# Interleaving the layer-norm units of x and loading adj between the loads of x, in a two-pass graph layer kernel

### Which function is being tuned?

```python
h = jnp.maximum(_layernorm(x, axis=-1), 0.0)
u = par_u[0] * par_u[1] * (diag_u[:, None] * h[:2048] @ W_u) + h[:2048]
i = par_i[0] * par_i[1] * (diag_i[:, None] * h[2048:] @ W_i) + h[2048:]
e = jnp.concatenate([u, i], axis=0)
g = adj @ (adj.T @ e)
out = _layernorm(g) * ln_gamma + ln_beta + h
return x + out
```

### What was edited?

- The steps of the five units are interleaved on VectorE and ScalarE: the next unit's mean and centring run ahead of the square sum and the scaling of the one before.
- The normed rows go to five scratch banks of the set (ego_rows) and not to e_sb, and the other scratch lies in rest_kept.
- The rest groups of panel 0 are loaded into the last eight blocks of the set that panel 2 fills first, and those of panel 1 into rest. Their copies to rest_kept wait for all of e.
- The loads of adj begin between the loads of x. The first set of panel 2 waits for all readers of the scratch and of panel 0's rest groups.
- GpSimd adds the normed rows to x after its copies for panel 0, and beta after those for panel 1; the loads of gamma and beta are issued in panel 1.
- The diagonals are loaded as ten rows of 512 numbers, scaled there, turned by four small TensorE transposes and copied to their columns by ScalarE.
- VectorE repeats t of panel 0 after five of its transposes and not after eight. In panel 0 TensorE's order of sum_t, turn_ego and times_W is another.

```diff
+            if p == 0:
+                return set_rows(2, 0)[:, SET - REST_RB:, :]
+            return rest[:, :, :]
+
         def nat_rows(p, g):
             if g in REST:
                 k = REST.index(g)
-                return rest[:, k * RB:(k + 1) * RB, :]
+                return rest_rows(p)[:, k * RB:(k + 1) * RB, :]
             k = g % SET_GROUPS
             return set_rows(p, g // SET_GROUPS)[:, k * RB:(k + 1) * RB, :]
 
         def landed(p, g):
 
             if g in REST:
-                return rest_in[REST.index(g)]
+                return rest_in[REST.index(g) + (0 if p else len(REST))]
             return set_in[set_slot(p, g // SET_GROUPS) * SET_GROUPS + g % SET_GROUPS]
 
         def landings(p, g):
-            return 16 * (p + 1 if g in REST else (2 * p + g // SET_GROUPS) // SETS + 1)
+            return 16 * (max(p, 1) if g in REST else (2 * p + g // SET_GROUPS) // SETS + 1)
 
         def t_order(p):
...
 
 
+
         EGO = sets[:, set_slot(2, 0), :]
-        w_blk = EGO[:, 7 * BANK:7 * BANK + 2 * P].rearrange("p (s m) -> p s m", s=2)
+        w_blk = EGO[:, 5 * BANK:5 * BANK + 2 * P].rearrange("p (s m) -> p s m", s=2)
+
+        def ego_rows(u):
+            return EGO[:, u * BANK:(u + 1) * BANK]
+
+        diag_rows = rest_kept[0:GROUPS, 7 * BANK:8 * BANK]
 
         FREE = sets[:, set_slot(LAST - 2, 1), :]
...
         def ego_work(k):
-            return EGO[:, k * BANK:(k + 1) * BANK]
+            return rest_kept[:, k * BANK:(k + 1) * BANK]
...
             return t[:, u * UB:(u + 1) * UB, :]
 
-        def move_blocks(s):
+        def move_blocks(p, s):
             dst = rest_kept[:, :].rearrange("p (g a r c) -> p g a r c", g=len(REST), a=NQ, r=RB)
-            src = rest[:, :, :].rearrange("p (g r) c -> p g r c", r=RB)
+            src = rest_rows(p).rearrange("p (g r) c -> p g r c", r=RB)
             for a in range(NQ):
                 b = shifted(a, s)
                 yield (dst[b * Q:(b + 1) * Q, :, a, :, :], src[a * Q:(a + 1) * Q, :, :, b * SEG:(b + 1) * SEG])
...
             load_x(0)
             load_x(1)
+            load_x(2)
+            natural(0, 0)
             sp.wait_ge(w_zeroed, 1)
             for s, Wm in enumerate((W_u, W_i)):
                 for half in range(2):
                     sp.dma_start(w_blk[half * D:(half + 1) * D, s, half * D:(half + 1) * D], Wm[:, :]).then_inc(w_in, 16)
-            for u in range(2, PAIRS):
-                load_x(u)
+            natural(0, 1)
+            load_x(3)
+            natural(0, 2)
+            load_x(4)
+            natural(0, 3)
             def load_set(p, j):
                 n = 2 * p + j
                 if n == set_slot(2, 0):
                     sp.wait_ge(e_ready, PAIRS)
+                    sp.wait_ge(res_summed, PAIRS)
+                    sp.wait_ge(t_summed, t_count(0, REST[-1]))
+                    sp.wait_ge(moved_act, 1)
+                    sp.wait_ge(moved_pool, POOL_STEPS)
                 if n >= SETS:
 
                     sp.wait_ge(t_turned, (n - SETS) // 2 + 2)
@@ -244,17 +268,18 @@
                     natural(p, j * SET_GROUPS + k)
 
             def load_rest(p):
-                if p:
+                if p >= 2:
                     sp.wait_ge(t_summed, t_count(p - 1, REST[-1]))
                     sp.wait_ge(moved_act, p)
                     sp.wait_ge(moved_pool, POOL_STEPS * p)
                 for g in REST:
                     natural(p, g)
 
-            for p in range(2):
-                load_set(p, 0)
-                load_set(p, 1)
-                load_rest(p)
+            load_set(0, 1)
+            load_rest(0)
+            load_set(1, 0)
+            load_set(1, 1)
+            load_rest(1)
             for p in range(2, PANELS):
                 load_set(p, 0)
                 load_rest(p)
...
-                pool.wait_ge(ego_ready, u + 1)
-                pool.tensor_tensor(unit(x_sb, u), unit(x_sb, u), unit(e_sb, u), ALU.add).then_inc(res_summed, 1)
-
-            pool.wait_ge(affine_in, 16 * 2)
-            for u in range(PAIRS):
-                pool.wait_ge(res_summed, u + 1)
-                pool.tensor_tensor(unit(x_sb, u), unit(x_sb, u), per_column(beta_sb[:, :]),
-                                   ALU.add).then_inc(res_ready, 1)
-
             moved = 0
             for p in range(PANELS):
                 for g in REST:
                     pool.wait_ge(landed(p, g), landings(p, g))
                 if p:
                     pool.wait_ge(rest_summed, p)
+                else:
+                    pool.wait_ge(e_ready, PAIRS)
                 for s in POOL_MOVES:
 
                     if p == 0 and s == POOL_MOVES[0]:
+                        pool.wait_ge(fold_ready, 1)
+                    elif p == 1 and s == POOL_MOVES[0]:
+                        pool.wait_ge(res_summed, PAIRS)
+                    elif p == 2 and s == POOL_MOVES[0]:
                         pool.wait_ge(res_ready, PAIRS)
                     else:
                         pool.wait_ge(moved_pool, moved)
-                    for dst, src in move_blocks(s):
+                    for dst, src in move_blocks(p, s):
                         pool.tensor_copy(dst, src).then_inc(moved_pool, 1)
                     moved += NQ
+                if p == 0:
+                    pool.wait_ge(ego_ready, PAIRS)
+                    pool.wait_ge(moved_pool, moved)
+                    for u in range(PAIRS):
+                        pool.tensor_tensor(unit(x_sb, u), unit(x_sb, u), rows64(ego_rows(u)),
+                                           ALU.add).then_inc(res_summed, 1)
+                if p == 1:
+                    pool.wait_ge(affine_in, 16 * 2)
+                    pool.wait_ge(moved_pool, moved)
+                    for u in range(PAIRS):
+                        pool.tensor_tensor(unit(x_sb, u), unit(x_sb, u), per_column(beta_sb[:, :]),
+                                           ALU.add).then_inc(res_ready, 1)
 
             pool.wait_ge(moved_pool, moved)
             pool.wait_ge(t_turned, LAST)
...
         @block.scalar
         def _(act):
-            for n, par in enumerate((par_u, par_i)):
-                act.dma_start(par_sb[:, n, :], par.rearrange("(o n) -> o n", o=1).to_broadcast([P, 2])).then_inc(diag_in, 16)
-            for blocks, diag in ((slice(0, USER_BLOCKS), diag_u), (slice(USER_BLOCKS, ALL_BLOCKS), diag_i)):
-                act.dma_start(diag_sb[:, blocks].rearrange("p (g r) -> p g r", r=RB),
-                              diag.rearrange("(g p r) -> p g r", p=P, r=RB)).then_inc(diag_in, 16)
+            for groups, diag, par in ((slice(0, USER_GROUPS), diag_u, par_u), (slice(USER_GROUPS, GROUPS), diag_i, par_i)):
+                count = groups.stop - groups.start
+                act.dma_start(diag_rows[groups, :], diag.rearrange("(g n) -> g n", g=count)).then_inc(diag_in, 16)
+                act.dma_start(par_sb[groups, :], par.rearrange("(o n) -> o n", o=1).to_broadcast([count, 2])).then_inc(diag_in, 16)
             act.wait_ge(eps_ready, 1)
...
                 nc.scalar.activation(ego_work(4 + u % 2), h_ps[u][:, :], ACT.Copy).then_inc(egoT_ready, 1)
 
+            def relu(u):
+                act.wait_ge(normed, u + 1)
+                nc.scalar.activation(ego_rows(u), ego_work(u % 2), ACT.Relu).then_inc(ego_ready, 1)
+
+            def take_diag():
+                act.wait_ge(diag_turned, 1)
+                nc.scalar.activation(diag_sb[:, :].rearrange("p (g r) -> p r g", r=RB),
+                                     h_ps[PAIRS - 1][:, 0:ALL_BLOCKS].rearrange("p (r g) -> p r g", r=RB),
+                                     ACT.Copy).then_inc(diag_ready, 1)
+
             def move(p):
...
                     act.wait_ge(rest_summed, p)
+                else:
+                    act.wait_ge(e_ready, PAIRS)
                 for s in ACT_MOVES:
...
             squares(0)
-            for u in range(PAIRS):
-                root(u)
-                act.wait_ge(normed, u + 1)
-                nc.scalar.activation(unit(e_sb, u), rows64(ego_work(u % 2)), ACT.Relu).then_inc(ego_ready, 1)
-                if u + 1 < PAIRS:
-                    squares(u + 1)
-                egoT_copy(u)
-            for t, v in ((gamma_sb, gamma), (beta_sb, beta)):
-                act.dma_start(t[:, :], v.rearrange("(o n) -> o n", o=1).to_broadcast([P, D])).then_inc(affine_in, 16)
-            for p in range(PANELS):
+            root(0)
+            squares(1)
+            relu(0)
+            root(1)
+            egoT_copy(0)
+            squares(2)
+            relu(1)
+            take_diag()
+            egoT_copy(1)
+            root(2)
+            squares(3)
+            relu(2)
+            egoT_copy(2)
+            root(3)
+            squares(4)
+            relu(3)
+            egoT_copy(3)
+            root(4)
+            relu(4)
+            egoT_copy(4)
+            move(0)
+            take_tT(0)
+            take_quads(0)
+            for p in range(1, PANELS):
```

(130 more changed lines are left out.)

### What did one profiled run look like?

One profiled execution on the slowest core, in us unless ns is written; L12 is line 12 of the kernel. 1 busy time (PEld: TensorE's weight loads), 2 busy tenths in 40 slices (PEclk: granted clock), 3 DMA queues, 4 the chain that ended last, 5 costly groups with the idle time before them and its releaser, 6 DMA issues.

```text
span 408.9 us, 8279 instructions
## 1 busy us (share of the span) xinstructions
PE 382.4 (93%) x3740; PEld 153.1 (37%) x3740; DVE 285.1 (70%) x261; ACT 111.7 (27%) x135; POOL 105.3 (26%) x108
## 2 busy tenths in 40 slices
PE   0698996999999999999999999999999999999993
PEld 0434331343343334334333433433343343334463
DVE  4874999999837936983793698379269737926035
ACT  2322170710260071026007102500710250071031
POOL 1121580610160061016006102600610250072005
PEclk9999998999999999999999999999999999999998
DMA  6999979769939966992995699299579929400003
GB/s 192 389 386 386 381 259 340 277 222 375 387 100 367 387 224 229 393 387 78 371 386 218 235 393 387 78 372 387 211 238 392 386 85 369 178 3 2 2 2 128
DMA packets 57842, 108.16 MB, mean 264 GB/s; under 512 B 4048, under 2 KB 6608, under 8 KB 57808
## 3 DMA queue, kind: packets, MB, share of 16 engines
q1 hardware_dynamic: 55920, 107.55, 73.0%
q10 hardware_dynamic: 1888, 0.09, 0.3%
HBM read 106.32 MB, written 1.31 MB: 263 GB/s over the span
## 4 chain that ended last, share of the span: by engine, by line
PE 80%; issue 8%; POOL 4%; DMA 3%; DVE 3%; ACT 1%; POOLq 0%; SPq 0%
PE tT_ps L570 41%; PE h_ps L611 27%; PE h_ps L590 8%; PE tq_ps L580 2%; DMA rest<-in_adj_dram 2%; POOL rest_kept L304 2%; PE h_ps L556 1%; POOL x_sb L326 1%; DVE sets L436 1%; DMA x_sb<-in_x_dram 1%; DVE stats L434 1%; ACT sets L352 1%; ACT sets L341 0%; DVE stats L440 0%; POOLq L54 0%
## 5 line engine op out<-in xcount | busy, mean ns | idle before, releaser
L471 DVE STREAM_TRANSPOSE sets<-sets 128x2048 f32<-128x2048 f32 x80 | 176.6, 2274 | 0.2
L570 PE MATMUL tT_ps<-sets,e_sb 128*64 128x512 f32 x640 | 143.8, 601 | 0.0
L304 POOL COPY rest_kept<-rest 32x1024 f32<-32x1024 f32 x80 | 82.9, 1036 | 235.0 <-PE h_ps L590 230.7
L611 PE MATMUL h_ps<-sets,t_rep 32*64 32x512 f32 x2560 | 139.9, 589 | 0.6 <-ACT t_rep L376 0.6
L478 DVE STREAM_TRANSPOSE rest_kept<-rest_kept 128x2048 f32<-128x2048 f32 x20 | 45.0, 2288 | 69.0 <-POOL rest_kept L304 69.0
L361 ACT ACTIVATE rest_kept<-rest 32x1024 f32<-32x1024 f32 x80 | 84.3, 1054 | 27.1 <-PE h_ps L590 26.3
L611 PEld LDWEIGHTS h_ps<-sets,t_rep 32*64 32x64 f32 x2560 | 57.0, 132 | 82.1 <-issue 81.1
L570 PEld LDWEIGHTS tT_ps<-sets,e_sb 128*64 128x64 f32 x640 | 45.3, 138 | 86.8 <-issue 85.0
L368 ACT ACTIVATE tT_sb<-tT_ps 128x512 f32<-128x512 f32 x10 | 6.0, 598 | 155.9 <-PE tT_ps L570 155.9
L570 PE MATMUL tT_ps<-rest,e_sb 128*64 128x512 f32 x160 | 37.7, 612 | 3.5 <-DMA rest<-in_adj_dram 3.3
L590 PE MATMUL h_ps<-rest_kept,t_rep 128*64 128x512 f32 x160 | 36.1, 593 | 0.0
(11 more groups left out here) (49 smaller groups left out, 91.4 us busy)
## 6 DMA issues: line engine op xcount, KB each, us to landing
sets<-in_adj_dram SPq DMA_DIRECT2D x80, 1024.0 KB, 13.7
rest<-in_adj_dram SPq DMA_DIRECT2D x20, 1024.0 KB, 7.5
x_sb<-in_x_dram SPq DMA_DIRECT2D x5, 256.0 KB, 3.9
out_dram<-x_sb SPq DMA_DIRECT2D x10, 128.0 KB, 1.8
sets<-in_L_gnn_W_u_dram SPq DMA_DIRECT2D x2, 16.0 KB, 5.0
sets<-in_L_gnn_W_i_dram SPq DMA_DIRECT2D x2, 16.0 KB, 4.4
gamma_sb<-in_L_gnn_ln_gamma_dram ACTq DMA_DIRECT2D x1, 32.0 KB, 5.3
beta_sb<-in_L_gnn_ln_beta_dram ACTq DMA_DIRECT2D x1, 32.0 KB, 5.9
```

Of the source, the lines that this page charges most:

```text
L304: pool.tensor_copy(dst, src).then_inc(moved_pool, 1)
L471: nc.vector.transpose(tile, tile).then_inc(turned, 1)
L570: last = nc.tensor.matmul(tT_ps[p % 2][half * D:(half + 1) * D, :], e_sb[:, g * RB + r, :], nat_rows(p, g)[:, r, :], start=(g == 0 and r < ...
L611: nc.tensor.matmul(h_ps[a][j * D:(j + 1) * D, :], t_rep[part, s, b * D:(b + 1) * D], set_rows(p, j)[part, :, column:column + Q], start=(p ...
```

### What were the times without the change?

| | before |
|---|---|
| time, median of 3 | 410.58 us (409.61 to 410.73) |
| the profiled execution: its time, its span | 410.75 us, 408.9 us |
| busy, share of the span | PE 93%, DVE 70%, ACT 27%, POOL 26% |
| mean granted TensorE clock | 0.993 |
| read from HBM over the span | 106.32 MB |

### What did the forecast say?

Loads bound panel 0's second product: 57.9 + 5.4 us, less 1.0 for early adj, plus a 1.9 us last group and about 1 us lag, make 65.2 instead of 71.2: 6.0 us saved, 404.6 us, range 401.8 to 407.5.

### What happened to the run time?

Run time went down by 1.2%.

The changed kernel took 405.26 us (median of 8, 404.70 to 408.76) where the kernel before took 410.89 us beside it: a ratio of 0.9879, 95% interval 0.9857 to 0.9900. The profiled execution took 405.14 us with a span of 403.4 us, 5.5 us less than before. TensorE is busy for 382.1 us, as before (382.4 us); what went is idle time.

The account below looks back on a forecast made before the run.

Parts of the forecast that it names:

- The gap carries through: TensorE is busy without a gap from 130 to 360 us, so earlier gains or losses carry to the end.
- The new places remove the wait: End of panels 0 and 1: with own places for both panels' rest groups, the loads run on, not waiting until 60.8 us.
- The end of the loads, 64.3 us without an early start of adj: Panels 0 and 1: loads end at 57.9 us, plus 5.4 us for two missing groups, plus about 1 us of lag.
- The early start of adj, estimated at 1.0 us: Slow beginning, 307 GB/s from 5 to 10 us: adj loads between those of x fill part, ending loads 1.0 us sooner.
- The interleaved layer norm adds nothing, since the loads bound the stage: First stage: TensorE can start sooner, but the loads then bound the stage, so nothing was added.
- VectorE a near second bound, at 61.7 us: Panel 0: t ready at 47.3 us, copies of about 3.4 us and five transposes of 11 us end at 61.7 us.
- The diagonals and the moved GpSimd work are off the path: Diagonal loads and GpSimd's moved work were taken to be off the path.

### Why was the prediction right, and which of its terms were off?

The prediction named as the cause that panel 1's two rest groups were loaded too late: before, TensorE stood waiting for them between the first product of panel 1 and the second of panel 0, and everything behind carries such a gap to the end unchanged. That is the main cause of the measured gain. The loads of these groups were issued at 60.3 us before and at 46.0 us after, the last ended at 69.2 and at 62.9 us, and the second product of panel 0 began at 71.00 and at 65.36 us: 5.6 us, against 5.5 us of span and 5.6 us of time (410.89 to 405.26 us). With only the new places of the rest groups put into the kernel before, it took 407.10 us and the second product began at 67.22 us, so this part alone gives about 3.8 us. From this start to the end it is 337.9 us in the kernel before and 338.0 us in each of the six other profiled kernels.

Step by step:

- **The gap carries through.** Right. TensorE is busy for all of the 230 us from 130 to 360 us in both kernels, and the time behind the start is constant as said.
- **The new places remove the wait.** Right in effect, incomplete in mechanism. The change also makes panel 0's copies earlier: GpSimd's began at 51.5 us before and at 37.0 us after. With the wait on these copies put back in the changed kernel it took 405.85 us: the copies were over at 46.2 us and the load was issued at 46.95 us, so the wait held nothing up (the second product began 0.5 us later, a difference that was there before the wait). So in the changed kernel the earlier copies alone would have opened the way; the places alone did so in the kernel before. Earlier copies alone in the kernel before were not run.
- **The end of the loads, 64.3 us without an early start of adj** (57.9 for the loads of before, 5.4 for two more groups, 1 for the lag of the last). Too early by 1.1 us: with the new places alone the last load ended at 65.4 us. Most of this is the lag: from 0 to 65.4 us that kernel moved 354 GB/s or 23.2 MB, where the two panels, x and W are 22.4 MB. The prediction took the 1 us from no row; by these figures some 0.7 MB of later loads, 1.8 us at 387 GB/s, went ahead of the last one's end.
- **The early start of adj, estimated at 1.0 us.** Too small. With all of x loaded ahead of adj again the changed kernel took 407.71 us and not 405.26; its last load was issued 2.8 us later and ended 3.7 us later (0.9 us of this, in the landing, stay unexplained), and the second product began 3.1 us later. Against the kernel with the new places alone, the last load of the changed one ended 2.5 us sooner. The estimate fills only the stretch from 5 to 10 us, where the kernel before moved 307 GB/s and the changed one 369; in the first 5 us it was 70 and 167. Together that is 0.8 MB, 2.1 us of loads. This error and the one before it nearly cancel, by luck: 65.2 us was predicted for the end of the sum of panel 1's t, 64.9 us measured.
- **The interleaved layer norm adds nothing, since the loads bound the stage.** The reason is wrong: in the changed kernel VectorE sets the start. With the units in turn again VectorE ended its part at 66.4 us, TensorE waited for it for 1.29 us, and the second product began at 66.51 us, 1.15 us later. How much of this is the order is open: TensorE's first sum began 0.24 us later, and the rest came from slow first matmuls, whose length also differs by some 0.5 us between kernels that are alike up to there. The time, 406.22 us, doesn't show it by itself, as its interval overlaps the changed kernel's.
- **VectorE a near second bound, at 61.7 us.** Mis-sized: 65.2 us. The start of its copies (47.8 us, predicted 47.3) and its five transposes (11.1 us, predicted 11) came as forecast; the copies took 6.3 us and not 3.4.
- **The diagonals and the moved GpSimd work are off the path.** The diagonals were not tested alone. For GpSimd it is wrong, and this is where the 2.9 us went. GpSimd's additions to x now run at 45.8 to 52.1 us, beside those copies. With the additions put behind the copies these took 3.0 us, and the second product began 0.9 us sooner, at 64.43 us, with the loads as its only limit; 0.3 us of that is a last load that ended sooner. (The time was 404.53 us; its interval overlaps the changed kernel's.)

So the sum of panel 1's t ended 6.3 us sooner where 6.0 were predicted, and VectorE, a bound that the prediction had 3.5 us too early, let 5.6 us of this through. The total was right because the errors on the loads nearly cancelled and because loads and VectorE end within half a us of each other: 64.9 and 65.2 us. A forecast from one of them alone holds there, but it doesn't say what the next improvement is worth. Taking 2.8 us off VectorE was worth about 0.6 us.

### What carries over to other kernels?

Where a steady stage is bound by one engine, find the last start ahead of it and list all that must be done by then, each with its own end; the gain is the move of the latest. When a transfer waits for a buffer, look at who empties the buffer and when that work begins, as well as for a second buffer: either may do. Count work moved to another engine by what runs beside it in its new place, also when it is off the path itself. Before a shift of a microsecond between two traces is put down to an edit, find where it first arises, and see whether kernels that are alike up to there differ by as much.

### What did the runs show of the hardware?

VectorE's small copies stretched to the length of GpSimd's additions. In the chain of waits of the changed kernel (start, us):

```profile
48.45 1.27 DVE t_rep L544
...
51.02 1.27 DVE t_rep L549
...
52.30 0.29 DVE t_rep L549
```

GpSimd's five additions of that time take 6.35 us, 1.27 us each, and the copy is back at 0.29 us when they are over at 52.1 us:

```profile
45.79 6.35 POOL L331 TENSOR_TENSOR x_sb<-x_sb,sets 128x512 f32<-128x512 f32 x5
```

The Trainium skill, SBUF — State Buffer, section "Who interferes with whom", says that VectorE's copies in a two-port mode and GpSimd hold a shared port pair for a whole instruction while the other blocks. The trace agrees: 1.27 us for 0.29 us of work, one addition for one copy; that these copies ran in such a mode is not seen in it. VectorE's transposes don't suffer from the same additions: three of them took 6.70 us with the additions beside them, put behind the copies, and 6.70 us without.

TensorE's clock in the gap of the kernel before (windows, granted clock ahead of the DMA share):

```profile
62.00:64.00 2.00, 0.46 (x4) 0.00 (x0) 1.93 (x5) 0.00 (x0) 0.00 (x0) 1.00 0.86 298
...
66.00:68.00 2.00, 2.00 (x6) 0.58 (x6) 2.00 (x2) 0.00 (x0) 0.00 (x0) 0.50 1.03 375
68.00:70.00 2.00, 1.88 (x8) 0.34 (x6) 2.00 (x2) 0.00 (x0) 0.00 (x0) 0.85 1.05 393
```

After the idle stretch, from 62 to 66 us, the granted clock is 0.50, the lower level of 1.2 GHz, while one group is summed, and it is back before the last group (1.94 us, as at the full 2.4 GHz). That group waited for its load until 69.2 us anyway, so the clock cost nothing on the path. In the changed kernel the granted clock reads 1.00 from 55 to 75 us. The Trainium skill, TensorE: Matmul & The Clock Gate, Part 1, says that the gate halves the clock after idleness; the trace agrees.
